# Router weights of one expert tile in four spread over partitions by GpSimd transfers in place of a matmul

## The chip, the cores and the metric

One core of one Trainium2 chip runs the whole kernel as one launch. The metric is device time in microseconds (us). Three runs of the kernel before gave 3336.51, 3345.40 and 3352.95 us; the median is 3345.4 us. Engines are named as the profile names them: PE is the matmul engine, PEld its weight load, DVE the vector engine, ACT the activation engine, POOL is GpSimd, SP only issues transfers.

## The reference

The kernel computes two layers of a graph network with 1250 nodes of width 768. The change touches only the mixture of experts of the first layer. It has 8 groups s of 64 experts m, each expert a small two-layer network (16 to 32 to 16), of which a node uses the best four of each group, weighted by a softmax:

```python
z = einsum('nd,sdr->nsr', xf, P)                 # 1250 x 8 x 16
scores = einsum('nsr,smr->nsm', z, C)
topv, topi = top_k(scores, 4); w = softmax(topv)
h = gelu(einsum('nsr,nskrh->nskh', z, W1[s, topi]) + b1[s, topi])
yl = einsum('nskh,nskhr->nskr', h, W2[s, topi]) + b2[s, topi]
comb = einsum('nskr,nsk->nsr', yl, w)
out = gelu(comb @ G1 + g1b) @ G2 + g2b
```

The kernel computes all 64 experts of a group and multiplies by a weight that is zero for those not chosen.

## The kernel before

The router stage leaves the weights as `wT`, 128 partitions x 4 x 1250 f32: the experts of groups 2i and 2i+1 stand on partitions 0 to 63 and 64 to 127 of slice i. It also leaves them as two f16 parts (`w16`, and `wp` as loaded from DRAM).

The stage `expert_stage` (line 3156) runs `Fori` over 4 pairs of groups on each engine. A pair is 2 x 3 x 16 = 96 steps q: group u, chunk c of 417, 417 or 416 nodes, tile j of 128 hidden rows (4 experts x 32). 24 chunks of 16 steps, 384 steps in all. One step is:

- PE, `hidden(q)` (line 3248): `hps[:, q % 3]` = hidden rows of tile j.
- ACT (line 3302): gelu of it into `gel[:, q % 3]`.
- PE, `weights(q)` (line 3255): the constant `spread` matrix copies each of the tile's four expert weights onto 32 partitions, into PSUM `wps[:, q % 3]`.
- DVE (line 3330): `wgel[:, q % 12] = gel * wps`.
- PE, `sums(q0)` (line 3269), once for four steps (EG = 4): the second layer, into four column groups of `cps`. For the first four steps of a chunk a matmul on the biases (line 3263) comes before. `keep_sums` on DVE (line 3319) copies a finished chunk to `comb`.

The order on PE is written out by hand. Counted within a block of four steps that begins at q0, it is hidden(q0+2), weights(q0), hidden(q0+3), weights(q0+1), then the sums of the block that began at q0-8, then hidden(q0+4), weights(q0+2), hidden(q0+5), weights(q0+3). Each engine executes its own queue in order and waits on counting semaphores: `weights(q)` waits (line 3253 and after) until DVE has finished step q-3, since `wps` has three buffers; `hidden(q)` waits until ACT has finished step q-3; ACT waits for DVE's step q-3; DVE waits for ACT and for `w_done` of its own step.

POOL does only one thing in this stage, the ten additions at line 3233 (a bias row onto `x`), after it has waited for the bias row. SP stores the f16 weights (line 2920), loads the operands of the pair after (lines 2896 to 2905, 3203) and stores `comb` (line 3208). Nothing else runs in the stage. The router's last copies of the f16 weights inside the chip's on-core memory (SBUF) stand at line 2990, the store of its z parts at line 2979.

Of the kernel before, what the change touches and what calls it, by code (L numbers as in the profile page):

```python
# [36 lines left out]
ES, ER, EM, EH = 8, 16, 64, 32  # L37
EJ = EM * EH // 128
NPART = [(0, 0), (1, 0), (0, 1), (1, 1), (2, 0), (0, 2)]
ZK = len(NPART) * ER + 3  # L40
EG = 4
# [3114 lines left out]
def expert_stage(nc, first, parts, wT, comb_d, g2_d, x, mix_weights):  # L3156
# [9 lines left out]
    chunk = [(0, 417), (417, 417), (834, 416)]  # L3166
    per_chunk = EJ
    steps = 3 * per_chunk
    LEAD = 2
    W = 3 * EG  # L3170
    with Stage(nc, "expert") as S:
        z, w1, wp, spread, w2, b2 = first.z, first.w1, first.wp, first.spread, first.w2, first.b2
        gel = S.sb("gel", [128, 3, 512])
        wgel = S.sb("wgel", [128, W, 512])
        comb = S.sb("comb", [128, 2, N])
        g2 = S.sb("g2", [TP, D])
        g2_ld = S.sem("g2_ld")
        hps = S.ps("hps", [128, 3, 512])
        wps = S.ps("wps", [128, 3, 512])
        cps = S.ps("cps", [128, 2, 512])  # L3180
        in_ld, stored = [S.sem("in_ld0"), S.sem("in_ld1")], [S.sem("stored0"), S.sem("stored1")]
        h_done, w_done, gel_done, wgel_done, w2_done, comb_kept = (S.sem(s) for s in (
            "h_done", "w_done", "gel_done", "wgel_done", "w2_done", "comb_kept"))
# [4 lines left out]
        def at(q):  # L3188

            u, c, j = q // steps, q % steps // per_chunk, q % per_chunk  # L3190
            return u, c, 3 * u + c, j, chunk[c][0], chunk[c][1]

        with nc.Block() as block:
            @block.sync
            def _(sp):
# [5 lines left out]
                def load(s, u):  # L3201
                    first.load_parts(sp, s, u, in_ld[u])
                    sp.dma_start(wp[:, u, :], w_parts_d[bass.ds(s, 1), :, :].rearrange("a p n -> (a p) n")).then_inc(in_ld[u], 16)
                    first.load_second(sp, s, u, in_ld[u])
# [10 lines left out]
                with sp.Fori(0, ES // 2 - 1) as i:  # L3215
                    for u in range(2):

                        sp.wait_ge(w2_done, i * 2 * steps + (u + 1) * steps + W)
                        load(i * 2 + u + 2, u)
# [8 lines left out]
            @block.gpsimd  # L3228
            def _(pool):

                pool.wait_ge(g2_ld, 32)
                for t in range(NT):
                    nc.gpsimd.tensor_tensor(x[:, t, :], x[:, t, :], g2[:], ALU.add)

            @block.tensor
            def _(pe):
                pe.nop().then_inc(w2_done, W)
                with pe.Fori(0, ES // 2) as i:
                    base = i * (2 * steps)

                    def hidden(q):
                        u, c, ch, j, c0, cn = at(q)
                        if q % steps == 0:

                            pe.wait_ge(in_ld[u], i * 16 * n_in + 16)

                        pe.wait_ge(gel_done, base + q + 1)
                        pe.matmul(hps[:, q % 3, 0:cn], w1[0:ZK, u, j * 128:(j + 1) * 128], z[0:ZK, u, c0:c0 + cn],  # L3248
                                  start=True, stop=True).then_inc(h_done, 1)

                    def weights(q):
                        u, c, ch, j, c0, cn = at(q)

                        pe.wait_ge(wgel_done, base + q + 1)
                        pe.matmul(wps[:, q % 3, 0:cn], spread[:, j, :], wp[:, u, c0:c0 + cn],  # L3255
                                  start=True, stop=True).then_inc(w_done, 1)

                    def sums(q0):

                        u, c, ch, j0, c0, cn = at(q0)  # L3260
                        if j0 == 0:

                            pe.matmul(cps[0:32, ch % 2, 0:cn], b2[:, u, :], wT[:, bass.ds(i, 1), c0:c0 + cn],
                                      start=True, stop=False, tile_position=(0, 0), skip_group_check=True)
                        pe.wait_ge(wgel_done, base + q0 + EG + 3)
                        for e in range(EG):
                            j = j0 + e

                            pe.matmul(cps[32 * e:32 * e + 32, ch % 2, 0:cn],
                                      w2[:, u, j:j + 2, :].rearrange("p j r -> p (j r)"), wgel[:, (q0 + e) % W, 0:cn],  # L3270
                                      start=(j0 == 0 and e > 0), stop=(j0 + EG == EJ), tile_position=(0, 32 * e),
                                      skip_group_check=True).then_inc(w2_done, 1)

                    hidden(0)
                    hidden(1)
                    for q0 in range(0, 2 * steps, EG):
                        _, _, ch, j0, _, _ = at(max(q0 - 2 * EG, 0))
                        if q0 >= 2 * EG and j0 == 0:

                            pe.wait_ge(comb_kept, i * 6 + ch + 1)  # L3280

                        for e in range(EG):
                            if e == LEAD and q0 >= 2 * EG:
                                sums(q0 - 2 * EG)
                            if q0 + e + 2 < 2 * steps:
                                hidden(q0 + e + 2)
                            weights(q0 + e)
                    sums(2 * steps - 2 * EG)
                    sums(2 * steps - EG)
# [14 lines left out]
            @block.vector  # L3304
            def _(dve):

                dve.nop().then_inc(wgel_done, 3)
                dve.nop().then_inc(comb_kept, 2)
                with dve.Fori(0, ES // 2) as i:
                    base = i * (2 * steps)  # L3310

                    def keep_sums(ch):
                        u, c = ch // 3, ch % 3
                        c0, cn = chunk[c]
                        if c == 0:

                            dve.wait_ge(stored[u], i * 16 * EG + 16 * EG)
                        dve.wait_ge(w2_done, base + (ch + 1) * per_chunk + W)
                        dve.tensor_copy(comb[:, u, c0:c0 + cn], cps[:, ch % 2, 0:cn]).then_inc(comb_kept, 1)

                    for q in range(2 * steps):
                        u, c, ch, j, c0, cn = at(q)
                        if ch and j == 2 * EG:
                            keep_sums(ch - 1)
                        dve.wait_ge(gel_done, base + q + 4)
                        dve.wait_ge(w_done, base + q + 1)
                        if q % EG == 0:

                            dve.wait_ge(w2_done, base + q + EG)
                        dve.tensor_tensor(wgel[:, q % W, 0:cn], gel[:, q % 3, 0:cn], wps[:, q % 3, 0:cn],  # L3330
                                          ALU.mult).then_inc(wgel_done, 1)
                    keep_sums(5)

# [607 lines left out]
```

## Time and profile before

| | us |
|---|---|
| median of the runs | 3345.4 |
| the profiled execution, whole time | 3347.18 |
| its span, from the first to the last instruction | 3345.4 |
| PE busy | 2861.0 |
| DVE busy | 2255.7 |
| ACT busy | 1481.6 |
| POOL busy | 582.0 |

The whole time of the profiled execution lies 1.8 us above its span, and 1.8 us above the median of the runs. Times in the trace count from the start of the span. The expert stage is the stretch from about 1897 to 2163 us. "idle before" a group, with "<-" and a name, is the time in which its engine stood still just before it, and what ended that. A DMA view of a stretch gives packets, megabytes and mean GB/s, and for each queue the share of the 16 DMA engines' time that its packets took: q1 is the queue that SP issues to, q0 the one that POOL issues to.

### The profile page before, as it was taken

The page shows a single profiled execution, that of the slowest core. Times are in us where ns is not written, and L with a number is a line of the kernel's source. Part 1 is how long each engine was busy: PE and PEld are TensorE (multiplying, and loading weights), DVE is VectorE, ACT ScalarE, POOL GpSimd, SP SyncE. Part 2 cuts the span into 40 slices and gives each one's busy share as a digit, 9 for nine tenths or more (in the row PEclk, how much of TensorE's full clock was granted, in tenths as well). Part 3 has the DMA queues.
Part 4 walks back from the last instruction along what each step waited for, and adds up shares of the span by engine and source line. Part 5 has one row for each costly group of instructions (what it writes and reads, how often), then busy time and mean ns, then how long its engine had stood idle before and what let it go on. Part 6 is the DMA issues. An engine that isn't in the chain of part 4 may idle for free. (4 is left out here: it accounts for less than half of the span.)

```text
span 3345.4 us, 50895 instructions
## 1 busy us (share of the span) xinstructions
PE 2861.0 (86%) x17896; PEld 2536.1 (76%) x17896; DVE 2255.7 (67%) x4147; ACT 1481.6 (44%) x2468; POOL 582.0 (17%) x471
## 2 busy tenths in 40 slices
PE   4999997796999997898897599878999987898794
PEld 3899996685888997888896233248999977797794
DVE  6575544766843544797674888756688868897775
ACT  5465462242123332455242577621455533554355
POOL 2677783200000000220002300000000000220000
PEclk9999998998999998898998699979999988998897
DMA  9433326674224554886031311144302059884301
GB/s 280 77 48 58 51 20 186 206 200 118 71 60 126 171 159 126 206 178 142 24 77 48 82 42 44 48 150 133 93 26 67 24 142 244 194 167 112 83 13 48
DMA packets 265858, 363.21 MB, mean 109 GB/s; under 512 B 100987, under 2 KB 179324, under 8 KB 265534
## 3 DMA queue, kind: packets, MB, share of 16 engines
q1 hardware_dynamic: 176574, 272.11, 30.0%
q0 software_dynamic: 89088, 88.59, 13.5%
q8 instruction: 110, 1.80, 0.2%
q14 instruction: 86, 0.70, 0.1%
HBM read 277.60 MB, written 82.03 MB: 107 GB/s over the span
## 5 line engine op out<-in xcount | busy, mean ns | idle before, releaser
L213 POOL DMA_INDIRECT adj_d<-edge_val,edge_off x160 | 336.1, 2100 | 114.4 <-DMA adj_d<-edge_val,edge_off 52.3
L3330 DVE TENSOR_TENSOR expert_wgel<-expert_gel,expert_wps 128x417 f32<-128x417 f32 (+1 forms) x384 | 203.1, 584 | 56.8 <-PE expert_wps L3255 46.6
L2241 PE MATMUL gat00att_ops<-gat00att_h,gat00att_p 125*125 x1600 | 197.3, 289 | 47.8 <-DVE gat00att_p L2214 46.2
L2241 PEld LDWEIGHTS gat00att_ops<-gat00att_h,gat00att_p 125*125 125x125 f32 x1600 | 193.7, 202 | 51.5 <-issue 51.5
L2241 PE MATMUL gat10att_ops<-gat10att_h,gat10att_p 125*125 x1600 | 187.5, 280 | 42.7 <-DVE gat10att_p L2214 42.0
L3302 ACT ACTIVATE expert_gel<-expert_hps 128x417 f32<-128x417 f32 (+1 forms) x384 | 193.7, 519 | 64.0 <-DVE expert_wgel L3330 52.2
L2241 PEld LDWEIGHTS gat10att_ops<-gat10att_h,gat10att_p 125*125 125x125 f32 x1600 | 183.7, 195 | 46.7 <-issue 46.6
L737 ACT ACTIVATE xn_room<-perf_wide,perf_lnm 125x384 f32<-125x384 f32 (+2 forms) x228 | 113.7, 624 | 160.1 <-PE perf_wide L623 87.1
L1366 PE MATMUL fc_ps<-y_lo,fc_w_hi 128*128 128x512 f32 (+1 forms) x432 | 154.7, 358 | 21.0 <-DVE fc_w_lo L1411 21.0
L1531 PE MATMUL fc_ops<-fc_w_hi,fc_x_lo 128*125 128x384 f32 x480 | 163.5, 341 | 8.1 <-DVE fc_w_lo L1583 8.1
L599 PE MATMUL perf_wide<-y_lo,perf_qk_hi 128*128 128x416 f32 (+1 forms) x432 | 154.8, 358 | 17.3 <-DVE perf_qk_lo L783 17.1
L1531 PE MATMUL fc_ops<-fc_w_lo,fc_x_hi 128*125 128x384 f32 x480 | 163.1, 340 | 0.0
L1531 PE MATMUL fc_ops<-fc_w_hi,fc_x_hi 128*125 128x384 f32 x480 | 162.6, 339 | 0.0
L1366 PE MATMUL fc_ps<-y_hi,fc_w_lo 128*128 128x512 f32 (+1 forms) x432 | 155.1, 359 | 0.0
L1366 PE MATMUL fc_ps<-y_hi,fc_w_hi 128*128 128x512 f32 (+1 forms) x432 | 155.0, 359 | 0.0
L599 PE MATMUL perf_wide<-y_hi,perf_qk_lo 128*128 128x416 f32 (+1 forms) x432 | 153.4, 355 | 0.0
L599 PE MATMUL perf_wide<-y_hi,perf_qk_hi 128*128 128x416 f32 (+1 forms) x432 | 153.1, 354 | 0.0
L2194 DVE SCALAR_TENSOR_TENSOR gat00att_e<-gat00att_sh,a_s 125x1250 f32<-125x1250 f32 x80 | 118.4, 1515 | 49.6 <-DMA gat00att_sh<-shift_d 29.7
L3248 PE MATMUL expert_hps<-first_z,first_w 99*128 99x417 bf16 (+1 forms) x384 | 134.4, 354 | 9.4 <-SPq L3199 8.5
L3255 PE MATMUL expert_wps<-first_wp,first_spread 128*128 128x417 f16 (+1 forms) x384 | 135.1, 354 | 6.1 <-DVE expert_wgel L3330 6.1
L2194 DVE SCALAR_TENSOR_TENSOR gat10att_e<-sh,a_s 125x1250 f32<-125x1250 f32 x80 | 118.3, 1514 | 27.2 <-ACT gat10att_p L2151 14.7
L2131 POOL DMA_DIRECT2D gat00att_e<-logs_d x64 | 53.5, 984 | 444.2 <-DVE gat00att_e L2194 444.2
(517 smaller groups left out, 8209.7 us busy)
## 6 DMA issues: line engine op xcount, KB each, us to landing
fc_w<-in_L_mix_fc_w SPq DMA_DIRECT2D x96, 384.0 KB
gat00att_e<-logs_d POOLq DMA_DIRECT2D x32, 546.9 KB, 8.7
gat10att_e<-logs_d POOLq DMA_DIRECT2D x32, 546.9 KB, 7.6
adj_d<-edge_zero POOLq DMA_DIRECT2D x22, 546.9 KB, 15.3
gat00proj_adj<-adj_d POOLq DMA_DIRECT2D x20, 546.9 KB, 7.9
edge_keys<-keys_d SPq DMA_DIRECT2D x20, 437.5 KB
gat00att_sh<-shift_d SPq DMA_DIRECT2D x16, 546.9 KB
sh<-shift_d SPq DMA_DIRECT2D x16, 546.9 KB
```

What stands on the lines that cost most here:

```text
L213: edges.nc.gpsimd.indirect_dma_start(out=edges.adj_flat[u].rearrange("(n a) -> n a", a=1), out_offset=bass.IndirectOffsetOnAxis(ap=edges.o ...
L599: ins = pe.matmul(wide[:, c, 0:cn], qk_parts[wp][:, 1 - side, kb, :], y_parts[yp][:, kb, c0:c0 + cn], start=(kb == 0 and n == 0), stop=(kb ...
L737: act.activation(out, in_, ACT.Exp, bias=lnm[0:parts, 0:1], scale=scale).then_inc(exp_done, 1)
L1366: ins = pe.matmul(ps[:, u, c0:c0 + cn], wp[:, u, kb, :], yT[yp][:, kb, c0:c0 + cn], start=(kb == 0 and n == 0), stop=(kb == KB - 1 and n = ...
L1531: ins = pe.matmul(ops[0:TP, t % 4, c * 512:c * 512 + half], xp[:, u, rows], wp[:, u, c * half:(c + 1) * half], start=(k == 0 and n == 0), ...
L2131: pool.dma_start(e[r0:r1, s % RING, :], logs_d[n, r0:r1, :], accum_op=ALU.add).then_inc(masked[n], 16)
L2194: dve.scalar_tensor_tensor(out=e[:, s % RING, :], in0=sh[:, u, 0, :], scalar=a_s08[:, bass.ds(hd, 1), s], in1=sh[:, u, 1, :], op0=ALU.add, ...
L2241: ins = pe.matmul(ops[0:TP, u, b, t * w:(t + 1) * w], p[:, s, (t0 + t) * TP:(t0 + t + 1) * TP], h[:, s, bass.ds(hd, 1), :], start=(s == 0 ...
L3248: pe.matmul(hps[:, q % 3, 0:cn], w1[0:ZK, u, j * 128:(j + 1) * 128], z[0:ZK, u, c0:c0 + cn], start=True, stop=True).then_inc(h_done, 1)
L3255: pe.matmul(wps[:, q % 3, 0:cn], spread[:, j, :], wp[:, u, c0:c0 + cn], start=True, stop=True).then_inc(w_done, 1)
L3302: act.activation(gel[:, q % 3, 0:cn], hps[:, q % 3, 0:cn], ACT.Gelu_apprx_tanh).then_inc(gel_done, 1)
L3330: dve.tensor_tensor(wgel[:, q % W, 0:cn], gel[:, q % 3, 0:cn], wps[:, q % 3, 0:cn], ALU.mult).then_inc(wgel_done, 1)
```

## The change

In each block of four steps the fourth (`COPIED = (3,)`, so j = 3, 7, 11, 15) gets its weights in another way. `weights(q)` returns at once for it. In its place POOL issues a transfer from `wT` (f32, four neighbouring partitions) that writes each of the four rows onto 32 partitions of a new tile `copied` (128 x 2 x 4 x 417 f32, two chunks deep): 4 transfers for a chunk, 96 in all. Those of chunk n are issued when DVE has finished chunk n-2. DVE's multiplication of such a step reads `copied` from SBUF in place of `wps` from PSUM, and the first of them in a chunk (j = 3) waits for all four transfers of the chunk; the other three of the chunk have no wait on a source of weights. The target of `w_done` for the other steps is counted without the copied ones. POOL's ten additions stand between the transfers: the first three chunks' before them, then those of chunks 3, 4 and 5 after every third addition.

```diff
+    COPIED = (3,)
+    spreads, copies = EG - len(COPIED), len(COPIED) * EJ // EG
...
+        copied = S.sb("copied", [128, 2, copies, chunk[0][1]])
+        copied_ld = [S.sem("copied_ld0"), S.sem("copied_ld1")]
...
+        def spread_before(q):
+
+            return q // EG * spreads + sum(1 for e in range(q % EG) if e not in COPIED)
...
+                def copy_weights(n):
+                    i, ch = n // 6, n % 6
+                    c0, cn = chunk[ch % 3]
+                    if n >= 2:
+                        pool.wait_ge(wgel_done, 3 + (n - 1) * per_chunk)
+                    for k in range(copies):
+                        j = k // len(COPIED) * EG + COPIED[k % len(COPIED)]
+                        row = ch // 3 * EM + 4 * j
+                        pool.dma_start(copied[:, n % 2, k, 0:cn],
+                                       wT[row:row + 4, i, c0:c0 + cn].unsqueeze(1).to_broadcast([4, EH, cn])
+                                       ).then_inc(copied_ld[n % 2], 16)
+
+                copy_weights(0)
+                copy_weights(1)
+                copy_weights(2)
                 pool.wait_ge(g2_ld, 32)
                 for t in range(NT):
                     nc.gpsimd.tensor_tensor(x[:, t, :], x[:, t, :], g2[:], ALU.add)
+                    if t % 3 == 2:
+                        copy_weights(3 + t // 3)
+                for n in range(6, 3 * ES):
+                    copy_weights(n)
...
-
+                        if q % EG in COPIED:
+                            return
                         pe.wait_ge(wgel_done, base + q + 1)
...
-                        dve.wait_ge(w_done, base + q + 1)
+                        by_copy = q % EG in COPIED
+                        if not by_copy:
+                            dve.wait_ge(w_done, i * spread_before(2 * steps) + spread_before(q) + 1)
+                            weight = wps[:, q % 3, 0:cn]
+                        else:
+                            if j < EG:
+                                dve.wait_ge(copied_ld[ch % 2], (i * 3 + ch // 2 + 1) * 16 * copies)
+                            weight = copied[:, ch % 2, j // EG * len(COPIED) + COPIED.index(q % EG), 0:cn]
...
-                        dve.tensor_tensor(wgel[:, q % W, 0:cn], gel[:, q % 3, 0:cn], wps[:, q % 3, 0:cn],
+                        dve.tensor_tensor(wgel[:, q % W, 0:cn], gel[:, q % 3, 0:cn], weight,
                                           ALU.mult).then_inc(wgel_done, 1)
```

## Rows read from the trace of the kernel before

**Rows 1.** Busy time by stretch: engines in us (count), granted clock, DMA share, GB/s.
```profile
1890.00:1900.00 10.00, 2.52 (x7) 0.89 (x8) 0.62 (x2) 3.87 (x7) 1.14 (x1) 0.50 0.37 84
1900.00:1920.00 20.00, 20.00 (x115) 7.37 (x113) 16.56 (x32) 15.18 (x30) 6.41 (x4) 0.92 0.72 179
1920.00:1960.00 40.00, 40.00 (x260) 13.91 (x259) 34.49 (x68) 31.43 (x63) 11.43 (x7) 1.00 0.16 37
```

**Rows 2.** Groups by line, 1898 to 2163 us: count, busy us, mean ns, idle before.
```profile
L3330 DVE TENSOR_TENSOR expert_wgel<-expert_gel,expert_wps 128x417 f32<-128x417 f32 x256 | 136.1, 585 | 45.8 <-PE expert_wps L3255 36.1 <-issue 8.2
...
L3255 PE MATMUL expert_wps<-first_wp,first_spread 128*128 128x417 f16 x256 | 92.0, 359 | 6.1 <-DVE expert_wgel L3330 6.1
...
L3330 DVE TENSOR_TENSOR expert_wgel<-expert_gel,expert_wps 128x416 f32<-128x416 f32 x128 | 67.8, 582 | 11.0 <-PE expert_wps L3255 10.4
```

**Rows 3.** Timeline of a block of four steps: start us, us, engine, line.
```profile
2018.72 0.35 PE L3248 MATMUL expert_hps<-first_z,first_w 99*128 99x416 bf16 x1
...
2018.90 0.34 PE L3255 MATMUL expert_wps<-first_wp,first_spread 128*128 128x416 f16 x1
...
2019.35 2.08 DVE L3330 TENSOR_TENSOR expert_wgel<-expert_gel,expert_wps 128x416 f32<-128x416 f32 x4 [0.32 <-PE expert_wps L3255]
...
2019.99 0.10 PEld L3255 LDWEIGHTS expert_wps<-first_wp,first_spread 128*128 128x128 f16 x1 [0.20 <-DVE expert_wgel L3330]
...
2020.27 0.91 PE L3269 MATMUL expert_cps<-expert_wgel,first_w 128*32 128x417 f32 x8
2021.11 0.10 PEld L3248 LDWEIGHTS expert_hps<-first_z,first_w 99*128 99x128 bf16 x1 [0.68 <-ACT expert_gel L3302]
```

**Rows 4.** Timeline of DVE over one chunk, from block to block.
```profile
2014.54 2.09 DVE L3330 TENSOR_TENSOR expert_wgel<-expert_gel,expert_wps 128x417 f32<-128x417 f32 x4 [0.50 <-PE expert_wps L3255]
...
2021.75 1.08 DVE L3330 TENSOR_TENSOR expert_wgel<-expert_gel,expert_wps 128x416 f32<-128x416 f32 x2 [0.32 <-PE expert_wps L3255]
2022.75 0.58 DVE L3319 COPY expert_comb<-expert_cps 128x417 f32<-128x417 f32 x1
2023.25 1.07 DVE L3330 TENSOR_TENSOR expert_wgel<-expert_gel,expert_wps 128x416 f32<-128x416 f32 x2
2024.82 0.59 DVE L3330 TENSOR_TENSOR expert_wgel<-expert_gel,expert_wps 128x416 f32<-128x416 f32 x1 [0.50 <-PE expert_wps L3255]
```

**Rows 5.** DMA from 1848 to 1850 us: a store from 128 partitions (line 2979).
```profile
DMA packets 309, 0.77 MB, mean 386 GB/s; under 512 B 0, under 2 KB 0, under 8 KB 309
...
q1 hardware_dynamic: 309, 0.77, 100.5%
```

**Rows 6.** DMA from 1899 to 1903 us: stores from 64 partitions (line 2920).
```profile
DMA packets 336, 0.80 MB, mean 200 GB/s; under 512 B 16, under 2 KB 16, under 8 KB 336
...
q1 hardware_dynamic: 336, 0.80, 96.1%
```

**Rows 7.** DMA from 1889.5 to 1892 us: SBUF to SBUF, 64 partitions (line 2990).
```profile
DMA packets 302, 0.49 MB, mean 195 GB/s; under 512 B 58, under 2 KB 302, under 8 KB 302
...
first_wp<-w SPq DMA_DIRECT2D x2, 125.0 KB, 2.3
```

**Rows 8.** DMA from 2162.7 to 2165.9 us: four stores from 16 partitions (line 3208).
```profile
q1 hardware_dynamic: 112, 0.32, 66.8%
```

**Rows 9.** POOL's transfer instructions, from the view of the tile adj_d: ns min/median/max.
```profile
L141 POOL DMA_DIRECT2D adj_d<-edge_zero x24: 640/1384/2382, 18.3 to 64.1; - x24
L102 POOL DMA_DIRECT2D gat00proj_adj<-adj_d x20: 539/539/627, 540.2 to 628.9; - x20
```

**Rows 10.** Groups by line: a DVE multiplication kind with both inputs in SBUF.
```profile
L825 DVE TENSOR_TENSOR perf_sq<-perf_sq,perf_more 96x416 f32<-96x416 f32 x48 | 28.2, 588 | 1.5
```

**Rows 11.** Timeline: the stage's first matmuls, and DVE's last instruction in it.
```profile
1897.43 1.22 PE L3248 MATMUL expert_hps<-first_z,first_w 99*128 99x417 bf16 x3 [8.54 <-SPq L3199]
...
2162.25 0.59 DVE L3319 COPY expert_comb<-expert_cps 128x416 f32<-128x416 f32 x1 [1.11 <-PE expert_cps L3269]
```

**Rows 12.** Groups by line: POOL's additions in the stage.
```profile
L3233 POOL TENSOR_TENSOR x<-x,expert_g 125x768 f32<-125x768 f32 x10 | 17.8, 1843 | 22.3 <-DMA expert_g<-g_d 22.3
```

## The prediction

> **What bounds the kernel now.** I read the view by stretch first. In the steady part of the expert stage PE is busy for all of 40 us at full granted clock, DVE for 34.5 and ACT for 31.4 [rows 1]. That names PE as the engine to look at, but not the instruction that sets the pace. The groups by line say that DVE's idle time before its multiplications, 45.8 + 11.0 us, was nearly all ended by the weights matmul, line 3255 [rows 2]. So the question is what makes that matmul late, and the timeline of one block of four steps answers it [rows 3]. DVE starts a run of four multiplications at 2019.35. The first is done 0.58 us later, and this releases `weights` of the step three further on at 2019.99; it is the last matmul ahead of the sums. The sums start at 2020.27 and hold PE until 2021.11; then come a hidden matmul and the weights matmul, which in the round before started at 2018.72 and 2018.90 (0.19 us after the sums), and 0.45 us after its start (2018.90 to 2019.35) DVE goes on. The circle is 0.64 + 0.28 + 0.84 + 0.19 + 0.45 = 2.40 us, and DVE's next run does start at 2021.75 [rows 4]. DVE needs 2.08 of it and stands for 0.32.
>
> Once a chunk the sums have the bias matmuls with them and DVE has `keep_sums`; that block takes 2021.75 to 2024.82 = 3.07 us [rows 4]. A chunk is thus 3 x 2.40 + 3.08 = 10.28 us (2014.54 to 2024.82), 24 of them 246.7 us. The stage is longer, 1897.4 to 2162.8 [rows 11], by the start and three turns of the loop.
>
> **What the change removes.** 96 of 384 weights matmuls. One takes the place of about 0.18 us in PE's order (2018.72 to 2018.90, [rows 3]), so 96 x 0.18 = 17.3 us of PE's work. None of it lies on the circle: the matmul that goes is weights(q0+3), the last of the block, and the circle runs through weights(q0+1), the sums, hidden(q0+4) and weights(q0+2). Its place is after 2018.90 and ahead of 2019.99, where PE stood for 0.20 us waiting for DVE [rows 3]. Without it that wait is longer, and the sums start at the same moment. So I take 0 us for this. The bound on the other side is that every block falls to DVE's own work: 72 blocks x 0.32 us + 24 blocks x (3.08 - 2.08 - 0.58) = 23 + 10 = 33 us gained.
>
> **DVE's form.** 96 multiplications read both inputs from SBUF. The nearest row with both inputs there is 588 ns for 416 columns [rows 10], against 585 and 582 now [rows 2]. 96 x 0.004 us is nothing, and DVE has 0.32 us of slack in a block. The new targets of `w_done` need a second product of the loop's counter; I take 0 and bound it by one instruction issue hidden in that slack. The two inputs might block POOL's additions or be blocked by them: that is ten additions of 1843 ns [rows 12] at most, 18 us, in the first 60 us of the stage; I take 0.
>
> **POOL's queue.** A transfer costs POOL between 0.54 us (112 rows) and 1.4 us (224 rows written from a repeated source) [rows 9]; these have 128, so about 0.6 to 1.4 us, 2.4 to 5.6 us a chunk. That is under the 10.28 us. Behind POOL's new waits stand only its additions; nobody needs them before the next stage, and 18 us fit easily.
>
> **The transfers themselves.** This is where I see the price. A chunk needs 4 x 128 x 417 x 4 B = 854 KB. If they land within a chunk's time they are hidden: that needs 854 KB / 10.28 us = 83 GB/s. The trace has no transfer that writes one row out 32 times from four partitions, so I bound the rate by rows that read few partitions of SBUF. A store from 128 partitions moved 386 GB/s with the DMA engines fully busy [rows 5]. A store of rows of the same 2500 B from 64 partitions moved 200 GB/s with them 96.1% busy, 208 at full share [rows 6]. The 16 engines were as busy, at half the rate: it is the source that is slow. The SBUF copies from 64 partitions agree, 195 GB/s [rows 7]. So halving the partitions halved the rate, and 208 / 64 = 3.25 GB/s for each partition that is read. The four transfers of a chunk read 16 partitions: 52 GB/s together, and 854 / 52 = 16.4 us for a chunk.
>
> The other bound is the stores from 16 partitions each: 0.32 MB in 66.8% of 16 engines x 3.2 us, or 9.4 GB/s of busy engine, 150 GB/s with all 16 [rows 8]. By that a chunk lands in 5.7 us and is hidden. I take the 64-partition rows: they are long and steady, while the 16-partition stores last under a microsecond each, overlap, and read 64 partitions between them. But both stay in the range.
>
> The Trainium skill has a rule for this (SBUF — State Buffer, "Door 1: The DMA port swizzle"): four neighbouring partitions reach one of 16 DMA ports, of about 27 GB/s, and partitions 32 apart share it. By it the four transfers of a chunk read through two ports, which would give 854 / 54.4 = 15.7 us, an estimate from that page; the sum would be some 17 us lower. By that rule, the 386 and 208 GB/s of the trace agree (16 and 8 ports).
>
> **The sum.** With 16.4 us a chunk the transfers become the bound, and they run back to back, since those of chunk n+2 are issued at the end of chunk n: that is about 9 us after the landing for n (13 of 16 steps, and DVE's wait stands at step 3) and 11 with a lower clock, against 16.4 until those of n+1 are in. First landing: POOL can issue at about 1897.4 [rows 11]; plus 2 us to the first bytes (a small transfer takes 2.3 in all, [rows 7]), 16.4, and 3 us, an estimate, for the f16 stores that fill the DMA engines until about 1910 [rows 1, 6]: 1918.8. The last is 23 x 16.4 = 377.2 us later, 2296.0. From there to DVE's last copy: 8.5 us for 13 steps and 2.2 for the last sums: 2306.7. Now it is 2162.8. The change costs 143.9 us: 3347.2 + 143.9 = 3491, and the median lies 1.8 us under the profiled execution: 3489 us.
>
> PE would stand for some 6 us a chunk. After the idle start of the stage the granted clock was 0.50 and in the next 20 us 0.92 [rows 1], so some of each chunk will run at the lower level. That lengthens the 9 us after a landing, to 15 at the very most (half clock throughout); two such chunks, (15 + 2 + 16.4) / 2 = 16.7 us, hardly more than 16.4.
>
> **The rivals.**
>
> *Hidden transfers, not slower.* Place: DVE's wait at step 3 of a chunk. If reading few partitions is not slow, as in [rows 8], 5.7 us land under 10.28 and nothing changes: 3345 us. It decides at 83 GB/s. Against it stand the pairs of [rows 5, 6]. Chance 0.08.
>
> *Faster.* The same, and PE's relief reaches DVE: -33 us, 3312 us. It needs a circle other than the one that adds up to 2.40 to the hundredth. 0.02.
>
> *In turn.* The four transfers do not overlap but follow one another, so that four partitions are read at a time. By [rows 8] that is 150 / 16 x 4 = 37 GB/s, 22.8 us a chunk and 24 x (22.8 - 16.4) = 154 us on top: 3643; by [rows 6] 13 GB/s and far more, over 4000. For it: the copies of [rows 7], from two different halves, ran at the rate of one half. Against it: the stores of [rows 8] overlap, and POOL issues the four within 2.4 to 5.6 us with no wait between them. 0.09. The Trainium skill (DMA: Bandwidth & Descriptors, "Why a DMA increments its semaphore by 16 and not by 1") says that the number of engines is the largest that divides the outermost counts of both sides. Here these are 4 and 128, so four engines would carry a transfer and four transfers could run beside one another; no row of this case shows that.
>
> *In between.* A rate from 60 to 83 GB/s: 10 to 90 us slower, 3355 to 3435 us. 0.07.
>
> **The numbers.** Forecast, the transfers at about 52 GB/s the bound: 0.74; its own range is 3460 (15.7 us a chunk, or less at the start) to 3550 (bubbles of 2 us a chunk). The range over the cases is 3400 to 3660: it holds the forecast, the slower half of the in-between case and the near end of the transfers in turn, some 0.82 together. What is left out is the hidden case, the faster one, and transfers in turn at less than 37 GB/s. A measurement of this kernel can tell about 0.5%, 17 us. Slower by more than that: 0.74 + 0.09 + 0.06 = 0.89; within it: 0.08 + 0.01 = 0.09; faster: 0.02.
>
> **What would show it.** 288 weights matmuls in place of 384. 12,288 packets and 20.5 MB more on q0, at about 52 GB/s throughout the stage. DVE's idle time ended by the transfer of `copied`, some 6 us in each of 24 chunks. The expert stage from 1897 to about 2307. A block between two such waits at full clock still 2.40 us, which tests that the removed matmul was off the circle. The time is wrong if `copied` lands faster than a chunk, which a lack of such waits shows, or if the transfers of a chunk do not overlap, which 23 us or more between landings show.

## The result and the profile after

| | before | after |
|---|---|---|
| median of the runs, us | 3345.0 | 3570.1 |
| lowest and highest | 3336.5, 3353.0 | 3559.9, 3575.7 |
| ratio, 95% interval | | 1.066, 1.064 to 1.068 |
| span of the profiled execution | 3345.4 | 3558.1 |

The change costs 225 us. The forecast was slower by 144 us, with the transfers into `copied` as the new bound. The time lies inside the stated range of 3400 to 3660 us, but 20 us above 3550, the upper end that the forecast gave to its own case; only the part of the range that was there for slower cases holds it.

The page of the kernel after: the granted clock and the DMA share of the 40 slices (89 us each; the stage is slices 22 to 27), the queue that POOL issues to, and three groups by line.

```profile
PEclk9999999889999989999975787777999999899897
DMA  8334229762236548852126776656411019985211
...
q0 software_dynamic: 107520, 109.22, 20.8%
...
L3365 DVE TENSOR_TENSOR expert_wgel<-expert_gel,expert_wps 128x417 f32<-128x417 f32 (+1 forms) x288 | 159.8, 585 | 137.9 <-PE expert_wps L3283 128.7
...
L3283 PE MATMUL expert_wps<-first_wp,first_spread 128*128 128x417 f16 (+1 forms) x288 | 111.1, 386 | 134.2 <-DVE expert_wgel L3365 134.2
...
L3365 DVE TENSOR_TENSOR expert_wgel<-expert_gel,expert_copied 128x417 f32<-128x417 f32 (+1 forms) x96 | 65.8, 685 | 130.0 <-DMA expert_copied<-wT 130.0
```

The change does what it says: 288 weights matmuls, 96 multiplications from `copied`, and 20.6 MB more on q0 (the same line of before has 89,088 packets and 88.59 MB). The multiplication from PSUM still takes 585 ns, as in [rows 2]; DVE's idle time has gone from [rows 2]'s 57 us to 268, and 130 of that is ended by the transfers. Where the rest comes from is seen in the waits of the stage, from 1890 to 2400 us (waiter, what it waited for: us, times, longest).

```profile
POOL expert_copied L3247 <- DVE expert_wgel L3365: 360.8, 22, 41.4
...
DVE expert_wgel L3365 <- DMA expert_copied<-wT: 130.0, 11, 32.1
...
PE expert_hps L3275 <- DMA first_b<-in_L_ffn_b: 64.9, 4, 31.1
```

POOL waits 361 us for DVE: its own 0.66 us for a transfer bounds nothing. DVE waits 11 times for a chunk's weights, not 24 times. And there is a wait that the forecast did not have: PE's first hidden matmul of a group waits for SP's loads of its operands. DVE's timeline of after shows each kind (start, us; in brackets the idle time before and its releaser).

```profile
1927.70 0.59 DVE L3365 TENSOR_TENSOR expert_wgel<-expert_gel,expert_copied 128x417 f32<-128x417 f32 x1 [32.11 <-DMA expert_copied<-wT]
...
1940.33 5.25 DVE L3365 TENSOR_TENSOR expert_wgel<-expert_gel,expert_copied 128x417 f32<-128x417 f32 x1 [1.61 <-DMA expert_copied<-wT]
...
1982.48 0.59 DVE L3365 TENSOR_TENSOR expert_wgel<-expert_gel,expert_copied 128x417 f32<-128x417 f32 x1 [9.82 <-DMA expert_copied<-wT]
...
2043.07 0.59 DVE L3365 TENSOR_TENSOR expert_wgel<-expert_gel,expert_wps 128x417 f32<-128x417 f32 x1 [7.70 <-issue]
...
2164.49 1.99 DVE L3365 TENSOR_TENSOR expert_wgel<-expert_gel,expert_wps 128x417 f32<-128x417 f32 x3 [31.97 <-PE expert_wps L3283]
```

32.1 us until the first chunk's weights have landed; one multiplication of 5.25 us in place of 0.59, while POOL adds; 8.6 to 17.7 us for transfers, mostly once in two chunks (9.82 here); 7.7 us at a turn of the loop, where before has 2.8 at most; and 32 us for a weights matmul that was itself held up by the operands.

SP's queue tells why the operands are late. First three loads of one group as before issues them (start, us on SP's queue), then loads of after:

```profile
1935.27 0.32 SPq L2896 DMA_DIRECT2D first_z<-z_parts_d  x1
1935.69 0.36 SPq L2897 DMA_DIRECT2D first_w<-w_parts_d  x1
1936.14 0.37 SPq L2896 DMA_DIRECT2D first_z<-z_parts_d  x1
```

```profile
2088.30 13.00 SPq L2897 DMA_DIRECT2D first_w<-w_parts_d  x1
2101.49 9.88 SPq L2896 DMA_DIRECT2D first_z<-z_parts_d  x1
2111.46 6.99 SPq L2897 DMA_DIRECT2D first_w<-w_parts_d  x1
...
2128.97 11.30 SPq L2897 DMA_DIRECT2D first_w<-w_parts_d  x1
```

An issue that took 0.3 to 0.4 us takes up to 13 us. The packets of both queues are counted on the same 16 DMA engines, and the reading here is that those of `copied` hold them. The DMA view of after in the stretch 2200 to 2240 us (packets, MB, share of the 16 engines) fits that:

```profile
DMA packets 1712, 1.97 MB, mean 49 GB/s; under 512 B 1295, under 2 KB 1295, under 8 KB 1711
...
q0 software_dynamic: 1634, 1.84, 67.8%
```

46 GB/s on q0 hold the engines for two thirds of their time, 68 GB/s at full share, where the stores of [rows 6] come to 208.

### The profile page after: what moved, and what is told of

Its sections match the earlier page's. It is cut to its first block and busy times, and to the rows that moved or that the text cites. A ratio compares the mean times of both kernels' runs of the same rounds, so it can differ in the third digit from the quotient of the medians.

```text
span 3558.1 us, 50819 instructions
## 1 busy us (share of the span) xinstructions
PE 2881.5 (81%) x17800; PEld 2528.5 (71%) x17800; DVE 2264.4 (64%) x4147; ACT 1480.9 (42%) x2468; POOL 641.5 (18%) x567
## 5 line engine op out<-in xcount | busy, mean ns | idle before, releaser
L3365 DVE TENSOR_TENSOR expert_wgel<-expert_gel,expert_wps 128x417 f32<-128x417 f32 (+1 forms) x288 | 159.8, 585 | 137.9 <-PE expert_wps L3283 128.7
L3283 PE MATMUL expert_wps<-first_wp,first_spread 128*128 128x417 f16 (+1 forms) x288 | 111.1, 386 | 134.2 <-DVE expert_wgel L3365 134.2
L3275 PEld LDWEIGHTS expert_hps<-first_z,first_w 99*128 99x128 bf16 x384 | 38.7, 101 | 209.1 <-ACT expert_gel L3330 110.7
L3365 DVE TENSOR_TENSOR expert_wgel<-expert_gel,expert_copied 128x417 f32<-128x417 f32 (+1 forms) x96 | 65.8, 685 | 130.0 <-DMA expert_copied<-wT 130.0
```

## The experiments

The kernel before, run beside them, had medians of 3346.5 to 3346.9 us. Several variants put a constant in place of the weights, to price one part at a time, and so compute something else. Five of the times below are of one execution and have no interval: those of the weights read twice, of half the columns, of the transfers beside the kernel before, and of the two without SP's loads.

**No transfers, everything else kept.**

```diff
-                copy_weights(0)
-                copy_weights(1)
-                copy_weights(2)
+                nc.gpsimd.memset(copied[:], 0.25).then_inc(copied_ld[0], 1)
...
-                    if t % 3 == 2:
-                        copy_weights(3 + t // 3)
-                for n in range(6, 3 * ES):
-                    copy_weights(n)
...
+                dve.wait_ge(copied_ld[0], 1)
```

> The kernel after with no transfers: the tile of copied weights is filled once with 0.25, so the weights of one tile in four are a constant, and nothing waits for a transfer. It shows what the removed matmuls are worth if the transfers cost nothing. Theory one (the removed matmul is off the circle that sets a block of four steps): blocks stay near the 2.34 us that the kernel after shows between two waits, a chunk near 10.0 us instead of 10.28, so about 3340 us, a ratio of 0.998; if POOL's additions hold up the multiplications with two inputs in SBUF, up to 14 us of that come back. Theory two (PE's relief reaches DVE): 33 us less than before, 3312 us, ratio 0.990.

Measured: 3347.0 us, ratio 0.9999 (0.9986 to 1.0011). The whole loss of 225 us is the transfers' doing, and the removed matmuls give nothing back with the rest of the change in place. But two effects cancel here. DVE's timeline has multiplications from `copied` that are slow exactly while POOL adds (1910.3 to 1930.1 us), and normal after:

```profile
1910.34 19.76 POOL L3254 TENSOR_TENSOR x<-x,expert_g 125x768 f32<-125x768 f32 x10 [13.63 <-DMA expert_g<-g_d]
```

```profile
1912.41 2.16 DVE L3358 TENSOR_TENSOR expert_wgel<-expert_gel,expert_copied 128x417 f32<-128x417 f32 x1
1916.49 1.98 DVE L3358 TENSOR_TENSOR expert_wgel<-expert_gel,expert_copied 128x417 f32<-128x417 f32 x1
...
1931.96 0.58 DVE L3358 TENSOR_TENSOR expert_wgel<-expert_gel,expert_copied 128x416 f32<-128x416 f32 x1
```

**The same without POOL's additions** (x lacks a bias):

```diff
-                for t in range(NT):
-                    nc.gpsimd.tensor_tensor(x[:, t, :], x[:, t, :], g2[:], ALU.add)
```

> As e1, and POOL's ten additions of the bias row left out as well. In e1 single multiplications of DVE with both inputs in SBUF took up to 2.2 us while an addition ran on POOL, against 0.59 us otherwise. Theory one (the two engines block each other there): without the additions those vanish and the time falls by about 7 us from e1's 3347 to 3340 us, a ratio of 0.998 to the kernel before. Theory two (the long ones are absorbed by the slack of 0.25 us a block): 3347 us as e1.

Measured: 3335.9 us, ratio 0.997 (0.995 to 0.998). 11 us less than with the additions. The six long multiplications of the variant above last 8.9 us, 5.4 more than six of 0.59, and the stage, from DVE's first multiplication to its last copy, is 6.4 us shorter here (257.7 in place of 264.1); the rest of the 11 was not traced. The additions do not cost this by themselves: the trace of before has the same ten (17.84 us from 1913.59), and DVE's blocks stay at 2.40 us beside them:

```profile
1919.41 2.08 DVE L3330 TENSOR_TENSOR expert_wgel<-expert_gel,expert_wps 128x417 f32<-128x417 f32 x4 [0.32 <-PE expert_wps L3255]
1921.81 2.08 DVE L3330 TENSOR_TENSOR expert_wgel<-expert_gel,expert_wps 128x416 f32<-128x416 f32 x4 [0.32 <-PE expert_wps L3255]
```

So it is DVE's form with two inputs in SBUF that the additions hold up, which the prediction put at 0 with a bound of 18.

**The circle: free the second tile instead of the fourth.** First with the additions, then without them; weights are constants in both.

```diff
-    COPIED = (3,)
+    COPIED = (1,)
```

> As e1 (no transfers, one tile in four multiplied with a constant 0.25), but with the second tile of each block free of its matmul instead of the fourth. The second weights matmul is the one through which the circle DVE, weights, sums, weights, DVE runs. Theory one (that circle sets 2.33 us a block): without it the next circle spans five steps, a block falls to DVE's own 2.08 us and the time to 3347 less about 72 x 0.25 + 24 x 0.3, so 3320 us, a ratio near 0.992. Theory two (PE's total work sets the pace, whichever matmul goes): the same as e1, 3347 us.

> No transfers, the copied weights a constant, GpSimd's ten bias additions left out (so the bias is missing from x, and the weights of one tile in four are a constant), and the tile freed of its weights matmul is the second of each block in place of the fourth. Theory 1, the circle of the prediction runs through the second weights matmul: taking it out shortens the block to about 2.25 us, and without the additions' block on DVE the whole kernel comes to about 3322 us, ratio 0.993. Theory 2, which tile is freed does not matter once the additions are gone: 3336 us, ratio 0.997.

Measured: 3334.6 us, ratio 0.996 (0.994 to 0.997), and 3323.9 us, ratio 0.993 (0.991 to 0.995): 12 us below the variants that free the fourth, 3347.0 and 3335.9. DVE's timelines over one chunk, from `keep_sums` to `keep_sums`, of the two variants without additions; first the fourth freed:

```profile
2050.80 0.58 DVE L3340 COPY expert_comb<-expert_cps 128x417 f32<-128x417 f32 x1
...
2055.12 0.59 DVE L3356 TENSOR_TENSOR expert_wgel<-expert_gel,expert_wps 128x416 f32<-128x416 f32 x1 [0.24 <-PE expert_wps L3275]
...
2057.45 0.59 DVE L3356 TENSOR_TENSOR expert_wgel<-expert_gel,expert_wps 128x417 f32<-128x417 f32 x1 [0.24 <-PE expert_wps L3275]
...
2060.79 0.59 DVE L3340 COPY expert_comb<-expert_cps 128x416 f32<-128x416 f32 x1
```

and the second freed:

```profile
2048.57 0.58 DVE L3340 COPY expert_comb<-expert_cps 128x417 f32<-128x417 f32 x1
...
2052.67 1.65 DVE L3356 TENSOR_TENSOR expert_wgel<-expert_gel,expert_wps 128x416 f32<-128x416 f32 x3
...
2054.92 1.59 DVE L3356 TENSOR_TENSOR expert_wgel<-expert_gel,expert_wps 128x417 f32<-128x417 f32 x3
...
2058.18 0.58 DVE L3340 COPY expert_comb<-expert_cps 128x416 f32<-128x416 f32 x1
```

A chunk takes 9.99 us with the fourth freed and 9.61 with the second, against 10.28 in [rows 4]; the blocks 2.33 and 2.25 against 2.40. The second lies on the circle, the fourth nearly not. But a block without its second matmul falls to 2.25 us, not to the 2.08 of DVE's own work: the first of the two expectations had 3320 us, and what sets the 2.25 was not traced.

**Where the transfers are slow: port or partition?** Call four neighbouring partitions a position, counted modulo 32. After reads four experts each from the source partitions 12, 28, 44 and 60 on (plus 64 for the second group of a pair), so two positions. The first variant moves them to 12, 24, 36 and 48, four positions, with the same 16 partitions read and the same bytes:

```diff
-    COPIED = (3,)
-    spreads, copies = EG - len(COPIED), len(COPIED) * EJ // EG
+    COPIED = (3, 6, 9, 12)
+    spreads, copies = EJ - len(COPIED), len(COPIED)
...
-                        j = k // len(COPIED) * EG + COPIED[k % len(COPIED)]
+                        j = COPIED[k]
...
```

> The kernel after with the copied tiles 3, 6, 9 and 12 of a chunk instead of 3, 7, 11 and 15. The bytes, the number and the shape of the transfers are the same; only their source partitions move, from 12, 28, 44, 60 to 12, 24, 36, 48 (each with its three neighbours). Theory one (the source partitions set the rate; partitions 32 apart share a way out, so before only two were in use and now four are): a chunk lands in about 8 us, half of 16.4, DVE's waits for it vanish but for the first, and the time falls from 3570 to between 3345 and 3375 us. Theory two (it is the four DMA engines for each transfer, or POOL's queue): nothing changes, about 3570 us.

Measured: 3432.1 us, ratio 1.024 (1.022 to 1.027), between the two expectations. 138 of the 225 us are gone. The edit also frees other matmuls of a block than the fourth, but that was worth 12 us above, so it cannot be the 138. DVE waits for transfers by 37 us in place of 130. Its q0 in the stretch 2200 to 2240 us, the same as shown of after above (1.84 MB, 67.8%):

```profile
DVE expert_wgel L3365 <- DMA expert_copied<-wT: 37.2, 8, 23.7
```

```profile
q0 software_dynamic: 2623, 2.88, 59.6%
```

2.88 MB in 59.6% of the engines' time is 121 GB/s at full share, 1.8 times after's 68. From 2215 to 2225 us it moves 0.85 MB, 85 GB/s: by that a chunk needs 10.0 us and not the 8 expected, about as long as its computation.

The second variant keeps the two positions and halves the number of partitions: the transfers for tiles 11 and 15 read the rows of 3 and 7 again.

```diff
-                        row = ch // 3 * EM + 4 * j
+                        row = ch // 3 * EM + 4 * (j % 8)
```

> As the change, but the transfers for tiles 11 and 15 read the rows of tiles 3 and 7 again (so the weights of a quarter of the experts are those of others). The same bytes, but 8 different source partitions in a chunk in place of 16, with the same two positions modulo 32. Theory 1, the limit is the port that partitions 32 apart share: nothing changes, 3550 to 3590 us. Theory 2, each source partition has its own rate of 3.25 GB/s, the prediction's reading: a chunk takes twice as long, 33 us, and the kernel about 3900 to 3950 us.

Measured: 3577.3 us, 2 us above the highest of after (3559.9 to 3575.7). DVE's wait for transfers:

```profile
DVE expert_wgel L3365 <- DMA expert_copied<-wT: 119.4, 10, 32.2
```

Had each partition a rate of its own, as the prediction reckoned with 3.25 GB/s, this would have been about 3900 us. So it is the number of positions that counts, not how many partitions are read. By the Trainium skill (SBUF — State Buffer, "Door 1: The DMA port swizzle") partitions 32 apart share a port; the two variants agree.

**Fewer bytes.** Each transfer moves half its columns (the other halves are a constant):

```diff
+                        hn = cn // 2
-                        pool.dma_start(copied[:, n % 2, k, 0:cn],
-                                       wT[row:row + 4, i, c0:c0 + cn].unsqueeze(1).to_broadcast([4, EH, cn])
+                        pool.dma_start(copied[:, n % 2, k, 0:hn],
+                                       wT[row:row + 4, i, c0:c0 + hn].unsqueeze(1).to_broadcast([4, EH, hn])
...
```

> The kernel after with transfers of half the columns (the other half of the copied weights is a constant 0.25): the same 12,288 packets, half the bytes. Theory one (bytes through the source): a chunk lands in about 8 us, no waits but the first, 3350 to 3380 us. Theory two (a cost for each packet or each transfer): a chunk still takes 16 us or more, about 3550 us.

Measured: 3415.6 us, between the two expectations and 69 us over the kernel before in place of 224. The cost goes with the bytes, not with the number of transfers and rows, which is that of after. By the forecast's rate a chunk's transfers would take 8.2 us, under the chunk's 10.3, and yet 69 us are lost; in this variant too DVE's first wait and PE's waits for operands (31 us, two times) are there.

**The transfers beside the kernel before.** All weights come by matmul as before; the transfers run and nobody reads them. POOL paces them by their own landings.

Against the kernel before:

```diff
+                    if n >= 2:
+                        pool.wait_ge(copied_ld[n % 2], 64 * (n // 2))
+                    for k in range(4):
+                        row = ch // 3 * EM + 4 * (4 * k + 3)
...
+                for u in range(2):
+                    pool.wait_ge(copied_ld[u], 64 * 12)
```

> The kernel before, all matmuls kept, with the 96 transfers running beside it into a tile that nobody reads; POOL issues those of chunk n when those of chunk n-2 have landed, and the stage ends when all have. It shows the rate of the transfers by itself and what they do to the others. Theory one (bytes through the source): 20.5 MB at about 50 GB/s, about 400 us from the stage's start to the last landing, so about 3490 us in all; the operand loads on SP's queue share the DMA engines with them and come late as in the kernel after, so PE waits for some of them. Rival (the 16.4 us are made by the coupling to DVE's progress): the transfers alone take under 265 us and the time stays near 3345 us.

Measured: 3629.1 us, more than after and 140 us over the larger of the two expectations. No computation waits for `copied`; POOL's last wait for it holds nothing up, since the last transfers are issued at 2291.9 us and DVE works on until 2444.7. The stage is long all the same, and one wait of this variant covers most of it:

```profile
PE expert_hps L3270 <- DMA first_b<-in_L_ffn_b: 255.5, 3, 94.9
```

With transfers always in flight SP's loads starve: PE waits up to 95 us for one group's operands. A slow stream costs without anyone waiting for its data.

**After without SP's loads** of the later groups' operands (groups 2 to 7 are computed with those of groups 0 and 1):

```diff
-                    first.load_parts(sp, s, u, in_ld[u])
-                    sp.dma_start(wp[:, u, :], w_parts_d[bass.ds(s, 1), :, :].rearrange("a p n -> (a p) n")).then_inc(in_ld[u], 16)
-                    first.load_second(sp, s, u, in_ld[u])
+                    for _ in range(n_in):
+                        sp.nop().then_inc(in_ld[u], 16)
```

> The kernel after with SP's loads of operands for groups 2 to 7 left out, so that those groups are computed with the operands of groups 0 and 1; the transfers and DVE's waits for them stay. It separates DVE's waits for transfers from what the transfers do to the loads. Theory one (the 81 us that the prediction missed are loads that came late because the transfers hold the DMA engines): PE's waits for loads vanish and the time falls to about the predicted 3489 us. Theory two (the transfers are the bound by themselves and the late loads lie in their shadow): it stays at 3550 us or above.

Measured: 3542.3 us, 28 less than after's median (18 less than its profiled execution). In the stage itself, again from DVE's first multiplication to its last copy, it is 24 us (460.2 in place of 484.1). The starved loads are a small part of after's loss, since the transfers go on landing while PE stands for them. This variant has the pace of the transfers with nothing of SP's loads in it. DMA of q0 in three stretches of this variant, 2066 to 2076, 2097 to 2107 and 2157 to 2167 us:

```profile
q0 software_dynamic: 644, 0.74, 75.3%
```

```profile
q0 software_dynamic: 355, 0.51, 89.5%
```

```profile
q0 software_dynamic: 487, 0.27, 27.8%
```

51 GB/s is what two positions give; most stretches with both chunks in flight have 45 to 51. The first stretch has 74 GB/s: there the chunks in flight belong to the two groups of a pair, one read from partitions below 64 and the other from above. So partitions 64 apart do not share; another such stretch, 2177 to 2187 us, has 0.78 MB. In the last little is in flight. POOL issues in pairs of chunks; the rounds of two start at 2055.9, 2086.6, 2123.0, 2164.2, 2195.1, 2235.2, 2276.6 and 2307.3 us, 18.0 us a chunk over 14 chunks, 15.4 in the mixed pairs and 18 to 21 in the others.

**Four positions, no loads.** What is the rest of the 85 us that the four-position variant has over the variant without transfers?

```diff
-    COPIED = (3,)
+    COPIED = (3, 6, 9, 12)
...
-                    first.load_parts(sp, s, u, in_ld[u])
...
+                    for _ in range(n_in):
+                        sp.nop().then_inc(in_ld[u], 16)
...
```

> The copied tiles are 3, 6, 9 and 12 (as in the variant with sources 12 partitions apart, 3432 us), and SP's loads of the operands of groups 2 to 7 are left out, so that those groups are computed with the operands of groups 0 and 1. It asks what the 85 us are made of that remain over the kernel without transfers (3347). Theory 1: mostly late operand loads, as DVE's wait of 15 us for a weights matmul shows; then without the loads 3360 to 3385 us. Theory 2: a chunk's transfers still take some 9 to 10 us, about a chunk's computation, and the waits for them stay; then 3400 to 3430 us, and DVE still waits for the copied weights by over 30 us.

Measured: 3411.9 us, so 20 for the loads and 65 still there. DVE's waits for transfers in this variant sum to 38.9 us, 23.6 of them at the first chunk; at the three turns of the loop it stands for 4.71, 4.33 + 2.69 and 5.00 + 1.86 us, 18.6 together in place of 8.1. What is left, some 16 us, was not separated; the granted clock of 0.83 from 1930 to 2000 us (1.00 from 1920 to 1960 in [rows 1]) may be part of it.

**The source in DRAM.** SP stores `wT` to DRAM, and POOL's transfers read it there; the bytes written are the same.

```diff
-                                       wT[row:row + 4, i, c0:c0 + cn].unsqueeze(1).to_broadcast([4, EH, cn])
+                                       w32_d[row:row + 4, i, c0:c0 + cn].unsqueeze(1).to_broadcast([4, EH, cn])
...
```

> The kernel after with the weights read from DRAM: the stage first stores wT there (slice 0 ahead of the first transfers, the rest after those of chunk 0 have landed), and POOL's 96 transfers have the same shape, four source rows and 128 destination partitions, but no source partition of SBUF. Theory one (the source partitions set the rate): a chunk lands in 4 to 7 us, SP's loads are not held up, the only lasting loss is some 5 us at the first wait: 3345 to 3365 us. Theory two (four DMA engines for each transfer, or the software queue itself): a chunk still takes 16 us and the time stays at 3500 to 3570 us.

Measured: 3391.8 us, ratio 1.014 (1.012 to 1.015), again between the two expectations. The waits of this variant, and a stretch of its DMA, 2020 to 2027 us:

```profile
DVE expert_wgel L3371 <- DMA expert_copied<-w_d: 17.8, 2, 10.2
```

```profile
q0 software_dynamic: 459, 0.74, 43.7%
```

0.74 MB in 7 us is 106 GB/s at 44% of the engines. The source was the limit: with it gone, no chunk but two is waited for. Still 45 us remain over the variant without transfers: 17.8 in those two waits, and 17.7 at the loop's turns, where DVE stands for 3.42 + 4.17, 4.26 + 4.72 and 4.11 + 5.16 us and that variant has 2.82, 2.75 and 2.57. The other 10 us were not separated; one multiplication from `copied` of 6.71 us may be part of them.

No variant with transfers comes near the kernel before. With weights for nothing the most that a freed tile gave is 12 us with the additions in place, and the cheapest transfers cost 45, so no version that beats both was run.

## Why the prediction was right, and where it was off

The direction and the bound came as forecast. The size did not: the loss is 1.6 times the 144 us, and the two steps that fed it most, the spacing of the landings and the loads, are answered below.

**What bounds the kernel (right).** The circle of 2.40 us through the second and third weights matmuls held: freeing the fourth changed a block by 0.07 us, freeing the second by 0.15, and the 33 us of the bound never showed. (In after itself an undisturbed block is 2.33 us, where the text expected 2.40.)

**The removed matmuls and DVE's form (sizes off, in opposite directions).** Both were taken at 0. Without additions, the variant that frees the fourth lies 11 us under the kernel before; 7 of these are the chunks (24 x 0.29), the other 4 were not traced. The additions then cost 11, inside the bound of 18: a multiplication with both inputs in SBUF does not run beside POOL's addition. In after one such multiplication takes 5.25 us and another 4.67. By the Trainium skill (SBUF — State Buffer, "Who interferes with whom") the two share a port pair under an exclusive lock; the rows agree. The text named this effect and put it at nothing; the two errors cancel in the variant without transfers, which is luck.

**POOL's queue (right).** 0.66 us for a transfer, at the low end of [rows 9]'s bracket. Once in after, at 2310.3 us, POOL stood for 8.7 us between two transfers of a chunk with nothing in the profile that it waited for; in the variant without loads once for 20.2.

**The transfers as the bound, and their rate (right, by a wrong reason).** 3.25 GB/s for each partition read gave 52 GB/s for 16 partitions. The runs showed that partitions have no rate of their own; two positions carry about 50 GB/s, and four 1.8 times as much for the same share of the engines. The number came out by luck: [rows 6] read 64 neighbouring partitions, eight positions with eight partitions on each, and after happens to read all eight partitions of its two positions, so that a rate by partition and one by position give the same 52. From [rows 5] to [rows 6] the number of positions stays and one of the two halves, below and above partition 64, goes; the runs show the halves to be separate. The rule of the Trainium skill (SBUF — State Buffer, "Door 1: The DMA port swizzle"), which the prediction had beside its sum, would give 54 GB/s, an estimate, and with 51 at best in the stretches above it was the better reading: it alone foretells that the variant at 12, 24, 36, 48 gains and that the one at 12, 28, 12, 28 does not change. The small stores of [rows 8] were rightly set aside.

**Back to back (the step that failed first).** The sum had a landing every 16.4 us. It was 18.0 in the variant without loads (by the rounds of issues), which is 23 x 1.6 = 37 us. Transfers of two chunks share the ports, land near each other, and the next are issued only 13 steps later, so that once in two chunks little is in flight (0.27 MB in 10 us); the rest is 45 to 51 GB/s in place of 52. The mixed pairs, which read both halves, give some back. That is also why DVE waits 11 times and not 24: when the first chunk of two has landed, the second is nearly there.

**First landing (too early).** 21.4 us after POOL's first issue were reckoned, 16.4 of them for chunk 0 alone. It took 35.9 (1891.8 to 1927.7). In this time q0 moved 1.38 MB, more than the 854 KB of chunk 0, since chunks 0 and 1 are issued together and share the ports, and SP's stores and loads moved 2.56 MB beside it. That is 14 us.

**SP's loads (missing from the sum).** Neither the loads nor the stands at the loop's turns were costed. The loads are worth 18 to 28 us of the time, 24 in the stage. At the turns DVE stands for 7.6, 8.8 and 7.5 us in the variant without loads, in place of 2.6 to 2.8; how much of that lies on the path was not separated.

Together, for the stage alone: from DVE's first multiplication to its last copy the sum had 2306.7 - 1899.2 = 407.5 us, and after took 484.1 (1893.54 to 2377.65), 77 more. The first landing gives 15 of these, counted from DVE's first multiplication (34.2 in place of 19.6), the spacing 37 and the loads 24, in all 76. The rest of the program was 8 us shorter in this execution than in that of before, which makes 69 us over the forecast; that the median lies 10 above this execution was not traced.

**The clock.** Granted 0.73 to 0.82 in the stage after the first landing, where [rows 1] has 1.00. The prediction let this lengthen only the steps after a landing, to between 9 and 11 us; from the landing at 1982.5 to POOL's next issue at 1993.4 it was 10.9. No run isolates what the clock costs beyond that, and it stays open.

**The rivals.** Hidden transfers and faster fell with the first DMA row. In turn would have needed landings 23 us apart; the rounds above are 15 to 21 a chunk, and four positions gave 1.8 times the rate for the same share of the engines, which transfers one after another could not do. In between is where two variants lie by their times, 3432 and 3416 us, the one with four positions and the one with half the bytes; after does not.

## What to carry to other kernels

A broadcast by DMA out of a few SBUF partitions ran at the rate of their few positions (about 50 GB/s from two), though the DMA engines could move 386 GB/s [rows 5]: reckon it by the positions of its source and the bytes written, and compare that with the time of the work it should hide behind. Transfers that are issued together land together; count the gap until the next are issued. Price them also for those who never read them: another queue's loads came up to 95 us late. And a matmul that an engine does in the shadow of a wait is nearly free: taking away the fourth of each block, 96 in all, gave 11 us of 3347 with the additions gone too.

## What the runs showed of the hardware that was not expected

- A stream through a slow source port costs other queues. SP's issue of one load went from 0.37 to 13 us, and in the variant with unread transfers PE waited 255 us in three stands, at a mean q0 rate of only some 50 GB/s. How the slow port does it, through the engines or otherwise, is not shown.
- DVE's stand at a turn of the loop went from at most 2.8 us to 7.7, and to 8.8 in the variant without loads, where nothing in the profile releases it. The instruction queue q14 has packets on the same DMA engines in these stands, so a late fetch of instructions is the likely cause; no run isolates it.
- Partitions 64 apart do not share what partitions 32 apart share: 74 and 78 GB/s against 45 to 51.
- DVE's multiplication with both inputs in SBUF took up to 5.25 us beside three POOL additions, in place of 0.59; the form with one input in PSUM stayed at 0.59 beside them.
- Packets are not rows: 18,432 more on q0 for 12,288 rows of mostly 1668 B, so 1.5 for a row in the mean; of all packets from 2200 to 2240 us three quarters are under 512 B.
